# Weight and destination carried with each scattered row of a mixture of experts, and the last attention in another order

## The edit

Each scattered row has two more columns, the index of its token's choice (its destination, from a constant "home") and its weight. The weights are therefore worked out ahead of the slots, and ScalarE copies the rows into wide buffers before they are scattered. DRAM is filled beforehand with spare rows of weight zero, whose destinations lie behind the real ones. ScalarE scales each tile's result by its weight as it leaves PSUM, and GpSimd scatters that tile to its destinations; after the last of a batch two plain DMAs load the rows in token order, and VectorE only adds them. In the attention all three engines' orders are new.

```diff
-        xs = part(arenaB, 0, NT2, P)
+        xs = part(arenaB, 0, NT2, ROW)          # ROW = P + 2
+        rows = [part(arenaB, (NT2 + 2 * TB * b) * ROW, 2, TB, ROW) for b in range(NB)]
+        def act_rows(act, b):
+            act.wait_ge(pv2_mm, NT)
+            act.wait_ge(*loaded["rank"])
+            act.wait_ge(ln_done, NT * 8 + (b + 1) * TB)
+            for k in range(2):
+                nc.scalar.copy(rows[b][:, k, :, 0:P], xn[:, b * TB:(b + 1) * TB, :])
+            nc.scalar.copy(rows[b][:, :, :, P], V["home"].rearrange("p (k q) -> p k q", k=2)).then_inc(rows_ready[0], 1)
...
-        def act_ys(act, g):
-            act.wait_ge(*past(tile_down, GROUPS2[g][1]))
...
-            nc.scalar.copy(ys[:, g % 4, 0:w], bank[4 + g % 2][:, 0:w]).then_inc(ys_ready[0], 1)
+        def act_ys(act, t):
+            act.wait_ge(*past(tile_down, t + 1))
+            nc.scalar.activation(ys[t // TILES][:, t % TILES, :], bank[4 + t % 2][:, 0:P], ACT.Copy, scale=xs[:, t, P + 1:P + 2]).then_inc(ys_ready[0], 1)
...
-        def pool_gather(pool, b):
...
+        def pool_home(pool, t):
+            b, j = t // TILES, t % TILES
+            pool.wait_ge(*past(ys_ready, t + 1))
+            nc.gpsimd.indirect_dma_start(out=A[f"ys_scratch{b}"], out_offset=bass.IndirectOffsetOnAxis(ap=home[:, b, j:j + 1], axis=0),
+                                         in_=ys[b][:, j, :], in_offset=None).then_inc(ys_out[b], 16)
...
+            for b in range(NB):                 # sync queue
+                sp.wait_ge(ys_out[b], 16 * TILES)
+                for k in range(2):
+                    sp.dma_start(back[b][:, k * TB:(k + 1) * TB, :], A[f"ys_scratch{b}"][k * S:(k + 1) * S, :].rearrange("(q p) d -> p q d", p=P)
+                                 ).then_inc(back_in[b][0], 16)
...
+        def vec_back(dve, st, b, k):
+            r = halves()[b]
+            if k == 0:
                 dve.wait_ge(moe_added, len(SHARED))
+                dve.wait_ge(*past(back_in[b], 32))
+            st.link(nc.vector.tensor_tensor(X[:, r, :], back[b][:, k * TB:(k + 1) * TB, :], X[:, r, :], ALU.add))
...
-                if i == NT2 - 5:
-                    vec_back(dve, st, 0, 0)
-                if i == NT2 - 3:
-                    vec_back(dve, st, 0, 1)
-                if i == NT2 - 1:
+                if i in (NT2 - 9, NT2 - 8):
+                    vec_back(dve, st, 0, i - (NT2 - 9))
+                if i == NT2 - 7:
+                    vec_moments(st, X, [0])
+                if i == NT2 - 4:
                     vec_normalise(dve, 9, X, xn, [0])
```

The attention's order on TensorE (before, then after); the tile loop after also holds the turning of batch 0 at its tile 27 and two of the three score products of tile 0 in its last two steps:

```diff
-            scores(0)
+            pe_scores3(pe, 0, 2)
             scores(1)
-            pe.wait_ge(*past(ys_ready, NG2))
+            pe.wait_ge(*past(ys_ready, NT2))
             pe_spin(5, 3, S)
+            turn(0)
             scores(2)
-            turn(0)
+            pe.wait_ge(s3_exp, 3)
+            pe_turn(pe, ln_done, NT * 9, xn, [1], TURN3)
             scores(3)
             turn(1)
+            pe.wait_ge(vw3_in, 16 * 4)
             product(0)
+            pe.wait_ge(ln_T, NB * 7 + 2)
+            scores(4)
             turn(2)
             product(1)
-            pe.wait_ge(s3_exp, 3 * (TB - 1) + 1)
-            pe_spin(0, 6, S)
-            pe_turn(pe, ln_done, NT * 9, xn, [1], TURN3)
-            pe.wait_ge(ln_T, NB * 7 + 2)
-            scores(4)
-            turn(3)
-            product(2)
-            product(3)
-            scores(5)
-            for n in (6, 7):
+            for n in range(5, NT):
                 scores(n)
                 turn(n - 2)
-                if n > 6:
-                    product(n - 3)
+                product(n - 3)
```

And on VectorE, whose additions of batch 1 (vec_back) stood between the maxima of tiles 3 and 4:

```diff
+            shifts(0)
+            shifts(1)
+            vec_norm3(dve, st, 0)
+            for k in range(2):
+                vec_back(dve, st, 1, k)
+            vec_moments(st, X, [1])
+            shifts(2)
+            turned(0)
+            vec_normalise(dve, 9, X, xn, [1])
+            vec_norm3(dve, st, 1)
+            shifts(3)
...
+            for n in range(5, NT):
+                shifts(n)
+                turned(n - 2)
+                vec_norm3(dve, st, n - 1)
+                added(n - 3)
```

More of the change, by code:

```diff
@@ L43 @@
 TILES = (2 * S + NE * (P - 1)) // P
+ROW = P + 2
 TILE_GROUPS = [(4 * g, min(4 * g + 4, TILES)) for g in range(-(-TILES // 4))]
@@ L75 @@
     "l3f": [("wfcT", HID3), ("wpT", HID3)],
-    "rank": [("before", P), ("below8", NE * NE), ("jrow", TILES)],
+    "rank": [("before", P), ("below8", NE * NE), ("jrow", TILES), ("home", 2 * TB)],
 }
@@ L359, in sync_loads @@
             for b in range(NB):
-                sp.dma_start(A[f"xs_scratch{b}"].rearrange("(p j) d -> p (j d)", p=P), A["moe"][:, 0:TILES * D]).then_inc(bias_rows, 16)
+                sp.dma_start(A[f"xs_scratch{b}"].rearrange("(p j) d -> p (j d)", p=P), A["spare"].rearrange("(p j) d -> p (j d)", p=P)).then_inc(bias_rows, 16)
             sp.wait_ge(y_mm, 2 * NB)
@@ L1862, in program @@
         lg, m8, ix8, ixf = sb("lg", P, NT, NE), sb("m8", P, NT, 8), sb("ix8", P, NT, 8, dt=U32), sb("ixf", P, NT, 8)
-        e2x, wa, wb = sb("e2x", P, NT), sb("wa", P, NT), sb("wb", P, NT)
+        e2x, esum = sb("e2x", P, NT), sb("esum", P, NT)
         f0_flat = f0[:].rearrange("p b h k -> p (b h k)")
@@ L1874, in program @@
         sil2 = [part(arenaB, 8576, S), part(xt_flat, 0, S), part(xt_flat, S, S)]
-        xs = part(arenaB, 0, NT2, P)
+        xs = part(arenaB, 0, NT2, ROW)
+        rows = [part(arenaB, (NT2 + 2 * TB * b) * ROW, 2, TB, ROW) for b in range(NB)]
         xsT, hTs, sils = part(packed["dft"], 1664, 2, S), part(packed["dft"], 2688, 2, HE), part(packed["dft"], 3200, 3, HE)
         hids = part(packed["ffn0"], 0, 2, HE)
-        ys = part(arenaB, 6528, 4, S)
+        ys = [part(arenaB, 6528, TILES, P), part(arenaB, NT2 * ROW, TILES, P)]
+        home = sb("home", P, NB, 16, dt=U32)
         back = [part(diag[:].rearrange("p i h c -> p (i h c)"), 0, 2 * TB, D), part(vfilm[:].rearrange("p b n -> p (b n)"), 0, 2 * TB, D)]
@@ L1884, in past @@
             return again[0], again[1] + n
+        rows_ready = (heads_ready, NB)
         oh_clear, oh_ready, rank_mm, slot_ready, woff_ready = (x2_ready, NB), (em_ready, NT), (am_mm, NT), (w_ready, NT // 2), (xk_ready, NT)
@@ L1890, in program @@
         xs_in = [loaded["ctx"], loaded["rows"], loaded["s4"], loaded["dft"]]
-        ys_stored = loaded["ffn0"]
-        back_in = [sem("back_in_first"), sem("back_in_last")]
+        ys_out = [sem(f"ys_out{b}") for b in range(NB)]
+        back_in = [loaded["head0"], loaded["cols"]]
         SHARED = [(NE, 0), (NE + 1, 0), (NE, 1), (NE + 1, 1)]
@@ L1925, in pe_turn_tiles @@
             for i in range(i0, i1):
-                ins = nc.tensor.transpose(bank[6 + g % 2][:, (i - i0) * P:(i - i0 + 1) * P], xs[:, i, :], ident)
+                ins = nc.tensor.transpose(bank[6 + g % 2][:, (i - i0) * P:(i - i0 + 1) * P], xs[:, i, 0:P], ident)
             ins.then_inc(xs_turned[0], 1)
@@ L1991, in pe_tiles @@
                         pe_turn_tiles(pe, g + 1)
+                    if i == NT2 - 3:
+                        pe_turn(pe, ln_done, NT * 9, xn, [0], TURN3)
+                else:
+                    pe.wait_ge(ln_T, NB * 7 + 1)
+                    pe_scores3(pe, 0, i - NT2)
                 t = i - 2
                 if t >= 0:
-                    g = OF2[t]
-                    t0 = GROUPS2[g][0]
                     pe.wait_ge(*past(tile_hT, t + 1))
[L1997 to L2001, removed]
+                    if t < 2:
+                        pe.wait_ge(moe_added, len(SHARED) - 1 + t)
+                    else:
+                        pe.wait_ge(*past(ys_ready, t - 1))
                     for c in range(2):
-                        ins = nc.tensor.matmul(bank[4 + g % 2][:, (t - t0) * P:(t - t0 + 1) * P], hTs[:, t % 2, c * P:(c + 1) * P],
+                        ins = nc.tensor.matmul(bank[4 + t % 2][:, 0:P], hTs[:, t % 2, c * P:(c + 1) * P],
                                                V["moe"][:, 2 * HE + c * P:NE * WE][:, bass.ds(off[t], P)], start=(c == 0), stop=(c == 1))
@@ L2011, in pe_tiles @@
                     ins.then_inc(tile_turned[0], 1)
-                if i == NT2:
-                    pe_turn(pe, ln_done, NT * 9, xn, [0], TURN3)
+        def act_rows(act, b):
[5 more added lines that the diff above has]
+            nc.scalar.copy(rows[b][:, :, :, P], V["home"].rearrange("p (k q) -> p k q", k=2)).then_inc(rows_ready[0], 1)
         def act_moe(act):
+            act_rows(act, 0)
             for n in range(NSTEP):
+                if n == 4:
+                    act_rows(act, 1)
                 if n == 3:
@@ L2026, in act_xsT @@
             act.wait_ge(*past(xs_turned, g + 1))
+            act.wait_ge(*past(xs_in[g % 4], 16 * (g // 4 + 1)))
+            b, j0, j1 = g // 4, GROUPS2[g][0] % TILES, (GROUPS2[g][1] - 1) % TILES + 1
+            nc.scalar.copy(home[:, b, j0:j1], xs[:, b * TILES + j0:b * TILES + j1, P])
             if g >= 2:
```

(174 more changed lines are left out.)

3 lines of the change are left out of this document (removed).

## The computation

```python
# mixture of experts (two shared experts run on every token)
logits = xf @ router_w.T + expert_bias
rw, sel = jax.lax.top_k(logits, 2)
rw = jax.nn.softmax(rw, axis=-1)
combine = einsum('tk,tke->te', rw, one_hot(sel, 8))
for e in range(8):                       # a scan in the reference
    out += combine[:, e, None] * (silu(xf @ w1[e].T) * (xf @ w3[e].T) @ w2[e].T)
x = x + out + shared
# cross attention, 16 heads of 64, 77 keys
sim = einsum('bhid,bhjd->bhij', q, k) * SCALE
x = x + softmax(sim, -1) @ v @ Wo + bo   # q is of the normalised x
# feed-forward: gelu, layer norm, ternary weights
```

## The kernel as it stood

| | before |
| --- | --- |
| median of 3 runs | 539.87 us (538.95 to 541.14) |
| the profiled execution: its time, its span | 538.83 us, 536.8 us |
| busy share of the span: TensorE, VectorE, ScalarE, GpSimd | 86%, 70%, 51%, 35% |
| scatter of rows to slots, 16: from issue to landing (median) | 2.2 us |
| gather of result rows, 16: from issue to landing (median) | 2.6 us |
| load of four tiles of rows (256 KB): from issue to landing (median) | 3.3 us |
| store of four tiles of results (256 KB): from issue to landing (median) | 2.3 us |
| expert tiles' loop; last attention; final feed-forward (start, us) | 390.1; 445.4; 509.3 |

### Profiler output for the unedited kernel

How to read it: one execution, slowest core, us unless ns; L and a number is a source line. 1 busy time by engine, 2 the same in 40 slices (tenths; PEclk the granted TensorE clock), 3 DMA queues, 4 the chain that set the end, 5 groups by cost and what they waited for, 6 DMA issues and landing times.

```text
span 536.8 us, 9397 instructions
## 1 busy us (share of the span) xinstructions
PE 459.1 (86%) x3063; PEld 320.4 (60%) x3063; DVE 378.2 (70%) x1371; ACT 271.2 (51%) x854; POOL 188.6 (35%) x220
## 2 busy tenths in 40 slices
PE   3950589999987999998898999999998988887976
PEld 2410589899653566677546646675665654654845
DVE  3799988946676476763586958886743467948776
ACT  2798467630423666652235634753233347647553
POOL 4999995030131900001300455015440425210042
PEclk9765569999999999999879999999999999999999
DMA  7206000000446000000001230000331211000001
GB/s 256 80 1 272 33 2 2 2 1 1 156 176 284 0 3 0 3 0 2 1 0 37 60 94 1 1 1 21 101 99 50 78 55 39 17 1 1 1 0 39
DMA packets 17845, 26.46 MB, mean 49 GB/s; under 512 B 1987, under 2 KB 15235, under 8 KB 17286
## 3 DMA queue, kind: packets, MB, share of 16 engines
q1 hardware_dynamic: 16774, 23.78, 12.8%
q0 software_dynamic: 1024, 2.10, 1.3%
HBM read 21.07 MB, written 6.77 MB: 52 GB/s over the span
## 4 chain that ended last, share of the span: by engine, by line
PE 60%; DVE 14%; POOL 11%; ACT 9%; issue 4%; DMA 1%; SPq 0%; ACTq 0%; DVEq 0%; POOLq 0%
PE bank L1988 4%; PE bank L269 4%; ACT arenaB L2408 4%; PE bank L1054 3%; PE bank L791 3%; PE bank L1100 3%; PE bank L1081 3%; PE bank L2003 2%; PE bank L2349 2%; PE bank L705 2%; PE bank L1724 2%; DVE arenaB L439 2%; PE bank L1697 2%; PE bank L262 1%; PE bank L873 1%
## 5 line engine op out<-in xcount | busy, mean ns | idle before, releaser
L218 POOL TENSOR_SCALAR rtmp<-mv 128x4 f32<-128x4 f32 x14 | 3.5, 249 | 130.4 <-DVE mv L197 106.3
L269 PE MATMUL bank<-in_ctx 128*128 128x512 f32 (+2 forms) x142 | 48.4, 472 | 0.0
L269 PEld LDWEIGHTS bank<-in_ctx 128*128 128x128 f32 x142 | 23.4, 195 | 17.0 <-issue 16.1
L1988 PE MATMUL bank<-arenaA,in_dft 128*128 x60 | 30.6, 594 | 1.7 <-issue 1.7
L2408 ACT ACTIVATE arenaB<-bank,arenaB 128x77 f32<-128x77 f32 x88 | 27.2, 356 | 9.0 <-DVE arenaB L2427 9.0
L1111 DVE TENSOR_REDUCE nmax<-bank 128x1 f32<-128x512 f32 x32 | 20.5, 684 | 13.2 <-PE bank L1054 13.2
L2048 ACT ACTIVATE in_dft<-bank 128x256 f32<-128x256 f32 x30 | 11.5, 383 | 33.5 <-PE bank L1988 33.5
L2215 DVE TENSOR_TENSOR in_ffn<-in_dft,bank 128x256 f32<-128x256 f32 x30 | 12.6, 418 | 22.1 <-ACT in_dft L2048 22.1
L439 DVE MATCH_REPLACE8 arenaB<-arenaB 128x77 f32<-128x77 f32 x128 | 26.8, 222 | 0.0
L276 ACT COPY xnT<-bank 128x512 f32<-128x512 f32 x14 | 8.2, 585 | 34.6 <-PE bank L262 34.5
L2003 PEld LDWEIGHTS bank<-arenaA,in_dft 128*128 128x128 f32 x120 | 15.7, 190 | 16.4 <-issue 16.4
(11 more groups left out here) (511 smaller groups left out, 1362.1 us busy)
## 6 DMA issues: line engine op xcount, KB each, us to landing
arenaA<-in_moe_dram SPq DMA_DIRECT2D x1, 3840.0 KB, 11.5
in_dft<-in_dft_dram SPq DMA_DIRECT2D x1, 2048.0 KB, 7.6
in_dft<-in_head_dram SPq DMA_DIRECT2D x1, 2048.0 KB, 7.5
arenaA<-in_l_dram SPq DMA_DIRECT2D x1, 2048.0 KB, 15.9
xs_scratch<-in_moe_dram SPq DMA_DIRECT2D x2, 960.0 KB
arenaB<-xs_scratch SPq DMA_DIRECT2D x6, 256.0 KB, 3.3
ys_scratch<-arenaB SPq DMA_DIRECT2D x6, 256.0 KB, 2.3
vw_scratch<-in_dft SPq DMA_DIRECT2D x32, 38.5 KB
```

The lines of the kernel that those rows point to most:

```text
L269: nc.tensor.matmul(bank[into][:, 0:width], ident, packed["ctx"][:, 0:width], start=True, stop=True)
L1988: nc.tensor.matmul(bank[i % 2][:], xsT[:, g % 2, (i - i0) * P:(i - i0 + 1) * P], V["moe"][:, bass.ds(off[i], 2 * HE)], start=True, stop=Tr ...
```

## On the chip

Run time went down by 1.7%.

The changed kernel takes 530.88 us (median of 4 runs, 530.26 to 531.03) against 539.41 us (4 runs, 538.93 to 541.14) for the kernel before: a ratio of 0.9834, 95% interval 0.9809 to 0.9858. It is 8.5 us faster. The span of the profiled execution fell by 7.7 us, from 536.8 to 529.1.

What follows compares the result with a forecast made beforehand. TensorE was taken to set the pace where the change acts. The attention would give 7 to 8 us and the loop 2 to 3 more, 10 in all, from 539.87 to 530 us, range 524.5 to 536.

Steps and rivals of the forecast that it cites:

- The main cause: Attention: batch 1 comes home tile by tile, so filler hole and drained pipeline go; 7 to 8 us less.
- The return path: After the last eviction: 1.3 us for the last issue, 2.2 landing, 3.3 reload, some 7 us.
- The attention's sum: First scores to first product of the final feed-forward: 56 to 57 us, down from 63.9.
- TensorE's work: Attention: 2.19 us of scores, 1.25 of transposes, 2.39 of product for each of 8 tiles, 46.6 us.
- The drain: End of the attention: 3 us in which the pipeline empties.
- The waiting and adding ahead of the third tile's maxima: Attention, batch 1's return: about 3 us stay there.
- The step that missed: Tile loop: scores of tile 0 inside it and lighter additions there bring 2 to 3 us more.
- VectorE's interruption: Tile loop: adding batch 0's returned rows makes down products wait 0.69 and 0.96 us; 2 to 3 us in all.
- The costs: Row copies and 30 small evictions on ScalarE, 14 more scatters on GpSimd at 1.26 us against 1.53 a tile, all fit.
- The slower outcome: Loop and attention: scatters queue, both reloads late, VectorE holds TensorE 6 us each; 542 us, chance of slower 0.04.

## Afterwards

### Why the prediction was right, and where a term of it missed

The prediction was 530 us (524.5 to 536), and the kernel takes 530.88 against 539.41 before.

**The main cause held: batch 1 returns early enough to be added before the attention's pipeline needs VectorE.** Before, its eight gathers came one by one after the loop, the last issued at 458.22; VectorE added it between tiles 3 and 4, from 467.23, TensorE ran 5.15 us of fillers (products whose results nobody reads), and the drained pipeline left VectorE idle for 6.08 us. Now the last tile is scattered home at 446.3 and VectorE adds the batch at 452.3, 0.1 us after it has normalised the first softmax. The attention fell from 63.8 to 56.0 us. Two rows of the kernel before, start and length first:

```profile
458.22 2.00 POOL L2082 DMA_INDIRECT vfilm<-ys_scratch,slot  x1 [0.30 <-issue]
...
467.23 0.60 DVE L2200 SCALAR_TENSOR_TENSOR X<-vfilm,wa,X 128x128 f32<-128x128 f32 x2
```

It takes both halves of the change. With the return path new and the attention's order old the kernel took 537.4 us; with the order new and the gathers old it took 540.4; before took 539.4. Separately they change the time by -2.0 us (-3.2 to -0.2) and +1.0 us (-1.1 to +2.6, not clear of noise), together by -8.5. The early return is worth little while VectorE's order comes to the rows only some 14 us after they have landed, and the new order is worth nothing while the eight gathers, issued 1.26 us apart, hold VectorE for 2.42 and 3.26 us and through it ScalarE for 8.78 and TensorE for 9.06. The two kernels with one half each ran in part at a lower TensorE clock in their traces, which cost 1.6 and 2.4 us; that is less than the 6.5 and 9.5 us by which they lie above the change. Which part of the new return path counts most (the scatter of each tile, the weighing on ScalarE, the wide rows) was not taken apart.

**The return path was sized well.** Forecast were some 7 us from the end of the last eviction (ScalarE's copy of the last result out of PSUM) to the reloaded rows: 1.3 for the last issue, 2.2 for landing, 3.3 for the reload. The chain has 6.1 (446.06 to 452.19): 0.27 ahead of the issue, since GpSimd had no scatter left over, 2.34 for the scatter, and 3.51 from the issue of the two reloads (448.68) to their landing, of which the chain shows 3.11 for the transfer that landed last. The Trainium skill, "DMA: Bandwidth & Descriptors", section "Anatomy of one DMA — SWDGE (gpsimd) path", fits such a transfer by 2.0 us plus its bytes at 436 GB/s, most of the 2 us being the wait for the write's receipt. That gives an estimate of 2.15 us for the 64 KB of a scattered tile, where the trace has a median of 2.2; and 2.6 for a reload of 256 KB, which SyncE issues here, not GpSimd, where the trace has 2.7 to 3.1. By that fit nearly all of the return is fixed cost.

**The attention's sum came out through two errors that cancel.** It was put at 56 to 57 us; with the 1.4 us of products that moved into the loop, which the prediction counted apart, it measured 57.4. That the sum is so close is partly luck. TensorE's work was put at 5.83 us a tile from the timeline's lengths, which overlap; in the chain a tile is 5.4, which is 3.4 us less for eight. The drain was put at 3 us. From 481.8, where the chain leaves the steady tiles, about 14 us of TensorE work remained (1.3 of scores, 3 x 1.1 of transposes, 4 x 2.23 of products, 0.4 of transposing batch 0 for the feed-forward) and took 19.8, so 6 were lost. The most of that is one wait: VectorE takes the moments of batch 0, a copy and an addition before the last softmax, and TensorE idles 2.65 us. Moving that softmax first took the kernel to 527.0 us, 3.9 below the change. In the change's trace a lower clock behind that wait cost another 1.6. The waiting and adding ahead of the third tile's maxima was forecast at 3 us and measured 2.75 (452.19 to 454.94).

**The step that missed is the loop.** For it, with lighter additions and two score products of the attention's first tile moved into it, the prediction took "2 to 3 more". The loop took 55.1 us against 55.4, with 1.4 us of score products moved into it; counted as the prediction counts, that is 1.7. VectorE's interruption did go: TensorE's waits for its copies, 2.4 us in four places before, 0.69 and 0.96 the longest, are gone. But batch 0's reciprocal deviation stands behind the scatter of a tile in GpSimd's order, so it is late, and TensorE lost 1.8 us to that. With it ahead of an earlier scatter, and the normalising one tile earlier, the loop took 53.3 us; the whole kernel took 530.1 then, so that what the 1.8 us are worth there stays open. The prediction read GpSimd for throughput (1.26 us a scatter against 1.53 a tile, which held: no backlog was left) and not for what stands in its queue behind a scatter. In all, 8.5 us came where 10 were forecast.

**The costs stayed off the path.** ScalarE's busy time from 390 to 445 us rose from 20.6 to 27.8 us and GpSimd's from 15.2 to 34.6. GpSimd's scatters of result tiles began behind those of batch 1's rows and had caught up by the seventh; from then on it waits for ScalarE. The first rows leave 1.1 us later than before (370.89 against 369.76). The loop begins 0.5 us later, but kernels with the same program up to there begin it anywhere from 388.6 to 391.7, so this is no measured cost.

**The slower outcome did not come about.** The prediction gave a small chance to 542 us: scatters that queue, both reloads late, and VectorE holding TensorE while it waits for them. Batch 0's reload was issued at 422.3 and used at 428.1 without a wait. It was a real danger for batch 1, as the kernel with the gathers put back in the new order shows: there VectorE waited for them, and at 540.4 us the gain was gone.

### What to carry to other kernels

When work returns from DRAM into a pipeline, two times have to meet: when the data lands, and when the consuming engine's fixed order comes to it; moving either alone brought 2.0 us or nothing here, both together 8.5. Issue the return piece by piece behind each producer, so that after the last one only a single transfer and the reload remain, and place the consumption where the engine stands when that lands. Then look at every small operation that shares a queue with the new work: one reciprocal deviation computed behind a scatter cost 1.8 us of the loop, and one softmax behind three small operations 2.9 us at the end.

### What the runs showed of the hardware

TensorE's clock does not follow the length of one wait. After 9.06 us of idling, in the kernel with the old gathers and the new order, the granted clock was 0.50 and 0.59 in the two windows of 5 us in which TensorE began again. Shorter waits went either way. In the change, TensorE idled 2.24 us before it took up batch 1, and the clock stayed at 1.00; it idled 2.65 us before the last softmax's transposes, and the clock fell to 0.76. In the kernel with batch 0 normalised earlier it was the other way round: 0.81 and 0.85 around the first wait (2.23 us), 1.00 behind the second (2.66 us). Windows of the change around its second wait:

```profile
490.00:495.00 5.00, 2.35 (x18) 2.16 (x17) 4.13 (x12) 0.82 (x2) 0.00 (x0) 0.90 0.01 3
495.00:500.00 5.00, 4.61 (x31) 4.41 (x31) 1.16 (x6) 1.35 (x3) 0.00 (x0) 0.76 0.00 0
```

A large VectorE operation got longer beside GpSimd. Normalising a softmax takes 1.44 us, but in the change, where GpSimd adds a bias at that moment, one of the eight takes 1.87. The three other kernels in which the two meet have one of 1.86 or 1.87 each; the two in which they never meet have all eight at 1.44.

```profile
458.56 1.28 POOL L1178 TENSOR_TENSOR tmp<-X,in_rows 128x512 f32<-128x512 f32 x1 [2.10 <-DVE xn L233]
...
459.27 1.87 DVE L2315 TENSOR_TENSOR arenaB<-arenaB 128x1232 f32<-128x1232 f32 x1
```

The Trainium skill, "SBUF — State Buffer", section "Summary: rules for kernel authors", states that where VectorE has two inputs in SBUF while GpSimd reads SBUF, the second to issue is blocked until the first has finished. GpSimd's addition had 0.57 us to run, and the operation got 0.43 longer, so the trace agrees in direction and about in size.
